# Column positions by broadcast transfer and two-block projection products, in place of selection products, in a convolution and deformable-convolution kernel

## The chip, the cores and the metric

The kernel runs on the 8 cores of one Trainium2 chip. Each core computes 8 of the 64 output channels for all 32 images; the cores exchange nothing. The metric is the device time of the slowest core, in microseconds (us), as the median of 3 runs.

## What is computed

The input is `x`, 32 images of 64 channels and 56 x 56 pixels. Two residual blocks follow one another:

```python
x = x + L0(_gn(x))     # group norm; 3x3 convolution with weights made per image from the pooled input
x = x + L1(_gn(x))     # group norm; deformable 3x3 convolution, then batch norm and relu
# L1, per pixel and tap k of 9:
om = conv3x3(x, w_off) + b_off                 # 27 channels: dy, dx, mask
py = dy + row + ky;  px = dx + column + kx     # where the tap samples
sampled = bilinear(x, py, px) * sigmoid(m)     # four neighbours; out of the image counts as zero
y = sum_k w[:, :, k] @ sampled_k + b
```

The kernel writes the bilinear weight of image column `c` for a tap at column position `px` as a tent, `relu(1 - |px - c|)`, and the same for rows. It projects first and samples afterwards: `z` holds, for each tap and each of the 8 own channels, the product of the 64 input channels with `w` at every pixel, image column on the partition. A sampling product then contracts the column tents `xw` with `z`, VectorE multiplies by the row tents `wy` and sums.

## The kernel before, in words

**Tiling.** Two images make a pair (16 pairs, `q`); a pair has 7 bands (`b`) of 8 rows. In the work on offsets the 128 partitions are 2 images x 2 column blocks of 28 columns x 32 rows: rows 0 to 8 of a group hold dx of the 9 taps, 9 to 17 dy, 18 to 26 the mask, one row holds ones and one the column number. `om` is this tile for one band, 128 x 224. On the side of `z` and `xw` the 32 partitions of a group are 32 image columns (0 to 31 for the left block, 24 to 55 for the right).

**Pipeline.** One flat loop of steps (`steps()`), one for each band, runs on every engine. In the step of band `g` of the whole run TensorE does: the sampling of `g` (8 slots, `h` = 0 to 7, half of the taps of a pair of rows in each; L583, 288 products), the projection of the row groups that band `g+1` needs (`project`, L537), the offset convolution of band `g+2` (`offset_tap`, L520), the turning of its offsets into pixel-on-partition form (`turn_offsets`, L548), the spreading of the column positions of band `g+1` (`spread`, L560) and the first block's convolution of a band two pairs ahead (`conv_tap`, L489). Between these lie the small products of the two norms and of the dynamic weights. Which slot an operation stands in is said by tables (`SPREAD_AT`, `DIST_AT`, `OFF_TAPS`, `CONV_TAPS` and so on); each engine runs its list strictly in order and waits on semaphores.

**Column positions before.** VectorE makes `om` (L998) and clamps it into `omx` (L1003). ScalarE rounds `omx` to float16 (`offset_high`, L754) and GpSimd computes the remainder (`offset_low`, L1259); both halves lie in `oh`. For each tap a product with the constant `sel` puts dx + column + tap - c on 32 partitions in the bank `Db` (18 products in five groups, L560). ScalarE takes the absolute value (`column_distance`, L785) and the tent (`column_tents`, L793), two taps at a time, into `xw`. `om` is also stored to DRAM (`offsets`, L374), for a general path that is entered only when an offset is large; it is not entered with these inputs.

**Projection before.** `bsp` is the normalised second input as float16, high part and remainder, 58 columns wide. For one image row, `project` runs 2 parts x 2 images x 2 column blocks, each product with 32 pixels as the stationary operand and the 72 columns of `w1` moving: 56 products for a group of 7 rows. There are 8 such groups for the 7 bands of a pair. The same `bsp` feeds the offset convolution, in part through the copy `bwin` with a shifted row (L349).

**Queues.** All transfers are issued by SyncE (SP), in order. In a step: four for `bwin`, four for `awin` (L337), and, in some steps of a pair, the load of a pair three ahead (L305), the store of `xn` (L364) or the eight stores of `x_own` (L369); then the wait for `om` and the store of the offsets (L374).

Of the kernel before, what the change touches and what calls it, by code (L numbers as in the profile page):

```python
# [21 lines left out]
BAND = 8  # L22
# [16 lines left out]
AW, BW, PADH = W + 2, W + 2, H + 2  # L39
# [13 lines left out]
ONE_ROW, PX_ROW = CH, CH + 1  # L53
TAP_PAIRS = ((0, 1), (2, 3), (4, 5), (6, 7), (8,))


def tap(k):
    return k // 3 - 1, k % 3 - 1


def tables():
    ident = np.eye(128, dtype=np.float32)
    grp = np.kron(np.eye(64, dtype=np.float32), np.full((2, 2), 0.5, np.float32))
    sel = np.zeros((2, 2, 32, TAPS, 2, BC), np.float16)
    ramp = np.zeros((2, 2, 32, BAND, BLK), np.float32)
    ramp[:, :, ONE_ROW] = 1
    for blk in range(2):
        ramp[:, blk, PX_ROW] = BLK * blk + np.arange(BLK)
        sel[:, blk, PX_ROW, :, blk] = 1
        for k in range(TAPS):  # L70
            sel[:, blk, k, k, blk] = 1
            sel[:, blk, ONE_ROW, k, blk] = tap(k)[1] - XOFF[blk] - np.arange(BC)
    sel_all = np.zeros((2, 2, 32, TAPS, 2, 64), np.float16)
    for img in range(2):
        sel_all[img, :, PX_ROW, :, img] = 1
        for k in range(TAPS):
            sel_all[img, :, k, k, img] = 1
            sel_all[img, :, ONE_ROW, k, img] = tap(k)[1] - np.arange(64)
# [8 lines left out]
                sel=sel.reshape(128, -1), sel_all=sel_all.reshape(128, -1), ramp=ramp.reshape(128, -1),  # L87
# [7 lines left out]
Z_OUT_AT = (1, 3)  # L95
RESIDUAL_AT = (0, 0, 0, 0, 0, 0, 0)
NORM1_AT, A_HIGH_AT = 3, (3, 7)
NORM2_AT, B_HIGH_AT = 0, (2, 5)
SIGMOID_AT = (3, 4)
GATE_AT, SPLIT_AT = 1, 2  # L100
SMALL_AT = (1, 4)
KERNELS_AT = 3
# [25 lines left out]
def build(nc, x, fc1t, fc2t, fc2b, cogt, w0t, wofft, boff, w1t, bias1, gamma, beta,  # L128
          ident_d, grp_d, sel_d, sel_all_d, ramp_d, rows_d, mix_d, tap_rows_d, image_rows_d, out):
    with ExitStack() as ctx:  # L130
# [6 lines left out]
        def sem(name):  # L137
# [12 lines left out]
        sel = sb("sel", [128, TAPS, 64], F16)  # L150
        sel_all = sb("sel_all", [128, TAPS, 128], F16)
        ramp = sb("ramp", [128, GPX])
        rows = sb("rows", [PXP, SPAN])
# [43 lines left out]
        oh = sb("oh", [128, 2, 2, GPX], F16)  # L197
        z = sb("z", [128, TAPS, OWN, ZROWS])
        dist = sb("dist", [128, 3, 2, GPX])
# [18 lines left out]
        Cv, Ob, Zp, Db = (bank(n) for n in ("Cv", "Ob", "Zp", "Db"))  # L218
# [5 lines left out]
                 "off_pe om_v omx_v oh_a oh_lo z_pe z_a pt_pe rel_v mask_a far_v abs_a tent_v wy_p "  # L224
# [1110 lines left out]
```

## Time and profile before

| | |
|---|---|
| median of 3 runs | 1867.05 us (1866.6 to 1883.13) |
| the profiled execution | 1880.71 us; span of its slowest core 1878.9 us |
| spans of the 8 cores in it | 1843.4 to 1878.9 us |
| busy share of the span | PE 86%, PEld 61%, DVE 80%, ACT 69%, POOL 36% |
| chain that ended last | PE 70%, issue 12%, DVE 9%, ACT 2% |
| DMA | 136.20 MB, mean 72 GB/s |

PE is TensorE's matrix products, PEld its weight loads, which run beside them; DVE is VectorE, ACT ScalarE, POOL GpSimd, SP the issuing queue. "Busy" is the time in which the engine has an instruction in execution; the chain is followed backwards from the last instruction, and "issue" in it is time in which an engine waited for nothing that the profile shows.

### The profile page before, as it was taken

To read this page: it belongs to the slowest core of one execution; us is meant where nothing else is said; L and a number is where in the kernel's file an instruction comes from. 1 tells how busy PE (TensorE), PEld (TensorE's weight loads), DVE (VectorE), ACT (ScalarE), POOL (GpSimd) and SP (SyncE) were. 2 spreads that over 40 slices of the span, in tenths; PEclk is the share of its full clock that TensorE was granted. 3 is DMA by queue.
4 is the path that set the end of the run, shared out by engine and by line. 5 is a ranking of instruction groups with operands and counts; after the bars stand their busy time and mean duration, and the time that the engine had idled before them with its cause. 6 is when DMAs were issued, how large, how long until landed. Compare 5 with 4: busy or idle time off the path is not lost.

```text
span 1878.9 us, 118939 instructions; the slowest of 8 cores (1843.4 to 1878.9 us)
## 1 busy us (share of the span) xinstructions
PE 1623.8 (86%) x53926; PEld 1140.9 (61%) x53926; DVE 1500.1 (80%) x2743; ACT 1298.2 (69%) x2280; POOL 678.0 (36%) x601
## 2 busy tenths in 40 slices
PE   4789999898889989889898998899899999887873
PEld 2456666566666666666666666666566666665652
DVE  6548888878888898878878887787878888777775
ACT  3468776777777777677777777677677778666652
POOL 6343343334333333333434333343334334222310
PEclk9879999899999999989999999999999999999885
DMA  5232232323223232222323222232222322211123
GB/s 153 56 105 58 68 90 57 86 59 89 59 68 88 60 88 61 76 70 69 88 58 89 63 84 64 67 81 62 84 55 68 91 69 57 61 44 54 43 57 100
DMA packets 113429, 136.20 MB, mean 72 GB/s; under 512 B 27345, under 2 KB 101521, under 8 KB 110869
## 3 DMA queue, kind: packets, MB, share of 16 engines
q1 hardware_dynamic: 112917, 128.52, 24.6%
q8 instruction: 426, 6.98, 1.7%
q14 instruction: 86, 0.70, 0.1%
HBM read 30.27 MB, written 44.96 MB: 40 GB/s over the span
## 4 chain that ended last, share of the span: by engine, by line
PE 70%; issue 12%; DVE 9%; ACT 2%; DVEq 0%; ACTq 0%
PE Vs L583 28%; PE Cv L489 15%; PE Ob L520 10%; PE Db L560 7%; PE Zp L537 4%; DVE prod L1035 4%; PE Ob L548 3%; PE Cv L462 1%; DVE yp L1044 1%; DVE dw L949 1%; PE Cv L451 1%; DVE rel L1011 1%; DVE dw L956 1%; DVE xa L965 1%; ACT dist L785 1%
## 5 line engine op out<-in xcount | busy, mean ns | idle before, releaser
L583 PE MATMUL Vs<-z,xw 32*56 32x48 f32 x32256 | 667.6, 220 | 105.5 <-issue 92.5
L583 PEld LDWEIGHTS Vs<-z,xw 32*56 32x56 f32 x32256 | 540.9, 132 | 310.0 <-issue 240.3
L1035 DVE TENSOR_TENSOR prod<-Vs,wy 120x432 f32<-120x432 f32 x896 | 507.5, 599 | 261.8 <-PE Vs L583 259.4
L785 ACT ACTIVATE dist<-Db 128x448 f32<-128x448 f32 (+1 forms) x560 | 280.9, 502 | 373.0 <-PE Db L560 368.4
L1044 DVE TENSOR_REDUCE yp<-prod 120x16 f32<-120x864 f32 x448 | 470.9, 1051 | 11.6
L489 PE MATMUL Cv<-asp,dw 128*64 128x448 f16 x2520 | 370.9, 375 | 10.6 <-DVE xa L965 4.5
L793 ACT ACTIVATE xw<-dist 128x448 f32<-128x448 f32 (+1 forms) x560 | 302.4, 540 | 17.8
L1250 POOL TENSOR_TENSOR bsp<-xn,bsp 64x784 f16<-64x784 f32 x128 | 211.9, 1655 | 275.9 <-ACT bsp L731 274.2
L520 PE MATMUL Ob<-bsp,woff 128*32 128x224 f16 x5376 | 233.6, 271 | 43.9 <-issue 43.4
L1239 POOL TENSOR_TENSOR asp<-xn,asp 64x784 f16<-64x784 f32 x128 | 207.7, 1623 | 171.8 <-ACT asp L731 165.7
L1259 POOL TENSOR_TENSOR oh<-omx,oh 64x224 f16<-64x224 f32 x224 | 135.8, 606 | 334.7 <-ACT oh L754 322.1
L1267 POOL TENSOR_TENSOR wy<-wy,mask 120x432 f32<-120x432 f32 x112 | 106.5, 951 | 371.2 <-DVE wy L1021 194.9
L560 PE MATMUL Db<-oh,sel 128*64 128x224 f16 x2016 | 211.4, 278 | 6.8 <-issue 3.7
L489 PEld LDWEIGHTS Cv<-asp,dw 128*64 128x64 f16 x2520 | 139.6, 112 | 104.1 <-issue 24.6
L520 PEld LDWEIGHTS Ob<-bsp,woff 128*32 128x32 f16 x5376 | 134.8, 97 | 74.0 <-issue 56.2
L731 ACT ACTIVATE asp<-xa,bi,sc 64x784 f16<-64x784 f32 x128 | 132.4, 1034 | 1.7
L731 ACT ACTIVATE bsp<-xa,bi,sc 64x784 f16<-64x784 f32 x128 | 132.4, 1034 | 1.6
L560 PEld LDWEIGHTS Db<-oh,sel 128*64 128x64 f16 x2016 | 80.8, 110 | 74.1 <-issue 57.3
L489 PE MATMUL Cv<-awin,dw 128*64 128x448 f16 x630 | 121.5, 379 | 1.7 <-issue 1.7
L754 ACT ACTIVATE oh<-omx 64x224 f16<-64x224 f32 x224 | 86.4, 386 | 36.6 <-DVE omx L1003 32.6
L537 PE MATMUL Zp<-w,bsp 128*32 128x72 f16 x7168 | 87.5, 202 | 16.7 <-issue 14.5
L520 PE MATMUL Ob<-bwin,woff 128*32 128x224 f16 x1344 | 96.4, 268 | 3.1 <-issue 3.1
(134 smaller groups left out, 1605.1 us busy)
## 6 DMA issues: line engine op xcount, KB each, us to landing
awin<-asp SPq DMA_DIRECT2D x448, 58.0 KB, 2.3
bwin<-bsp SPq DMA_DIRECT2D x448, 58.0 KB, 2.3
xa<-in_x SPq DMA_DIRECT2D x16, 1568.0 KB, 7.6
x<-xn SPq DMA_DIRECT2D x64, 392.0 KB, 3.4
offsets<-om SPq DMA_DIRECT2D x112, 112.0 KB
x_own<-xa SPq DMA_DIRECT2D x128, 24.5 KB
xa<-x_own SPq DMA_DIRECT2D x4, 784.0 KB, 10.3
out<-last_mem SPq DMA_DIRECT2D x8, 392.0 KB, 4.0
```

Of the source, the lines that this page charges most:

```text
L489: last = mm(bank[64 * i:64 * i + 64, 0:BPX], dw[:, q % 2, i, part, k * C:(k + 1) * C], pixels, start=(k + part == 0), stop=(k == TAPS - 1 ...
L520: last = mm(Ob[at:at + 32, 0:GPX], woff2[:, i, k, :] if paired else woff[:, k, part, :], pixels, start=(k + part == 0), stop=(k == TAPS - ...
L537: last = mm(Zp[at:at + 32, KO * r:KO * r + KO], bsp[:, i, 1 + ZG * j + r, col:col + BC], w1[:, part, :], start=(part == 0), stop=(part == 1))
L560: last = mm(Db[64 * i:64 * i + 64, GPX * n:GPX * n + GPX], sel[:, k, :], oh[:, g % 2, i, :], start=True, stop=True)
L583: last = mm(dst.rearrange("p (o k r) -> p o k r", o=OWN, k=TAPS)[:, :, k, :], xw[at:at + BC, g % 2, k, PXB * rp:PXB * rp + PXB], z[at:at + ...
L731: f(dst[lo:lo + 64, img, 1 + c * CROWS:1 + (c + 1) * CROWS, 1:1 + W], xa[lo:lo + 64, q % 3, c * CPX:(c + 1) * CPX].rearrange("p (r w) -> p ...
L785: f(dist[:, d % 3, :, :].rearrange("p a n -> p (a n)")[:, 0:n], Db[:, 0:n], ACT.Abs).then_inc(s["dist_a"], 1)
L793: f(xw[:, g % 2, first:first + n, :], dist[:, d % 3, 0:n, :], ACT.Relu, scale=-1.0, bias=1.0)\
L1035: v.tensor_tensor(prod[:, n % 2, i, :, :], Vs[u % 4][0:PXP, 0:m * OWN].rearrange("p (o m) -> p o m", o=OWN), wy[:, g % 2, 2 * rp + i, :, : ...
L1044: v.tensor_reduce(yp[:, q % 2, RPS * b + rp, :, :], prod[:, n % 2, :, :, :], AX.X, ALU.add)\
L1239: gp.tensor_tensor(asp[64 - lo:128 - lo, img, at, 1:1 + W], norm1_out(q, c)[lo:lo + 64, :].rearrange("p (r w) -> p r w", w=W), asp[lo:lo + ...
L1250: gp.tensor_tensor(bsp[64 - lo:128 - lo, img, at, 1:1 + W], xn2[lo:lo + 64, :].rearrange("p (r w) -> p r w", w=W), bsp[lo:lo + 64, img, at ...
```

## The change

Three things change, and the tables of slots with them.

1. `omx` becomes `om + place` on GpSimd (`positions`), where `place` holds column and tap number in the dx rows; the clamp, `offset_high`, `offset_low`, `oh`, `sel` and the 18 products of `spread` go. SyncE stores `omx` in place of `om`, waits for that store to land, and issues four transfers that read the 9 x 224 values of one group (8,064 bytes, contiguous in DRAM) once for each of its 32 partitions, into `dist`: 4 x 32 x 8,064 bytes = 1,032 KB for a band. ScalarE subtracts the column number as a bias inside the absolute value, three taps at a time.
2. `bsp` becomes 66 columns wide and holds the two blocks of 32 columns side by side, so that one product projects 64 positions: 28 products for a group of 7 rows. ScalarE and GpSimd write 896 values a row group and image in place of 784.
3. `turn_offsets` writes a bank of its own, `Tb` (the former `Db`). Offset taps no longer wait for the readers of the turned offsets, only for `om`.

```diff
-TAP_PAIRS = ((0, 1), (2, 3), (4, 5), (6, 7), (8,))
+PIECE = 3
+PIECES = TAPS // PIECE
-SPREAD_AT = {1: 0, 2: 1, 3: 2, 5: 3, 7: 4}
-DIST_AT = {1: 0, 2: 1, 3: 2, 5: 3, 7: 4}
-ROW_DIST_AT, ROW_TENT_AT, OFFSETS_AT, OFFSET_HIGH_AT, TURN_AT = 1, 1, 4, 7, 6
+DIST_AT = {4: 0, 5: 1, 6: 2}
+ROW_DIST_AT, ROW_TENT_AT, OFFSETS_AT, OFFSET_HIGH_AT, TURN_AT = 1, 0, 3, 7, 5
-OFF_TAPS = ((), (0, 3, 1), (4, 6), (2, 5, 7, 8), (), (), (), ())
+OFF_TAPS = ((0, 3), (1,), (4, 6, 2, 5), (7, 8), (), (), (), ())
-CONV_TAPS = ((), (), (), (), (), (0, 3), (1, 4), (6, 2, 5, 7, 8))
+CONV_TAPS = ((), (), (), (), (), (0, 3, 1), (4, 6), (2, 5, 7, 8))
...
# SyncE, for band g2, at the end of its step
-                    sp.wait_ge(s["om_v"], g2 + 1)
-                    sp.dma_start(om_d[g2], om[:, 0:GPX]).then_inc(s["om_st"], 16)
+                    sp.wait_ge(s["omx_p"], g2 + 1)
+                    sp.dma_start(om_d[g2], omx[:, :]).then_inc(s["om_st"], 16)
+                    if g2 >= 2:
+                        sp.wait_ge(s["xw_a"], PIECES * (g2 - 1))
+                    sp.wait_ge(s["om_st"], 16 * (g2 + 1))
+                    for grp_at in range(4):
+                        sp.dma_start(dist[32 * grp_at:32 * grp_at + 32, g2 % 2, :, :].rearrange("p k n -> p (k n)"),
+                                     om_d[g2, 32 * grp_at:32 * grp_at + TAPS, :].rearrange("k n -> (k n)").unsqueeze(0)
+                                     .broadcast_to([32, TAPS * GPX])).then_inc(dist_ld[g2 % 2], 16)
...
# TensorE, project
-                            for blk in range(2):
-                                at, col = 64 * i + 32 * blk, 1 + XOFF[blk]
-                                last = mm(Zp[at:at + 32, KO * r:KO * r + KO], bsp[:, i, 1 + ZG * j + r, col:col + BC],
-                                          w1[:, part, :], start=(part == 0), stop=(part == 1))
+                            last = mm(Zp[64 * i:64 * i + 64, KO * r:KO * r + KO], bsp[:, i, 1 + ZG * j + r, 1:1 + 2 * BC],
+                                      w1[:, part, :], start=(part == 0), stop=(part == 1))
...
# ScalarE
-                act.wait_ge(s["d_pe"], d + 1)
-                if d >= 3:
-                    act.wait_ge(s["xw_a"], d - 2)
-                f(dist[:, d % 3, :, :].rearrange("p a n -> p (a n)")[:, 0:n], Db[:, 0:n], ACT.Abs).then_inc(s["dist_a"], 1)
+                if j == 0:
+                    act.wait_ge(dist_ld[g % 2], 64 * (g // 2 + 1))
+                piece = dist[:, g % 2, PIECE * j:PIECE * j + PIECE, :]
+                f(piece, piece, ACT.Abs, bias=column[:, :]).then_inc(s["dist_a"], 1)
...
# VectorE, offsets
-                v.tensor_scalar(omx[:, :], om[:, 0:GPX], -W - 4.0, W + 4.0, ALU.max, ALU.min).then_inc(s["omx_v"], 1)
...
# GpSimd, in place of offset_low
+            def positions(g):
+                pool.wait_ge(s["om_v"], g + 1)
+                if g:
+                    pool.wait_ge(s["om_st"], 16 * g)
+                gp.tensor_tensor(omx[:, :], om[:, 0:GPX], place[:, :], ALU.add).then_inc(s["omx_p"], 1)
+                pool.wait_ge(s["omx_p"], g + 1)
```

**TensorE, a step in the middle of the run, from the projection into the offset taps, before** (Vs is sampling, Zp projection, Db spreading, Ob offsets; a float32 product stands once here and is recorded twice in the profile):

```order
L537 MATMUL Zp<-w,bsp 32x72 x56
L560 MATMUL Db<-oh,sel 64x224 x4
L583 MATMUL Vs<-z,xw 56x8x6 x16
L520 MATMUL Ob<-bsp,woff 32x224 x4
L520 MATMUL Ob<-bwin,woff 32x224 x4
L520 MATMUL Ob<-bsp,woff 32x224 x8
L520 MATMUL Ob<-bwin,woff 32x224 x4
L436 MATMUL Cv<-mv,grp 128x1
L560 MATMUL Db<-oh,sel 64x224 x4
L583 MATMUL Vs<-z,xw 56x8x6 x20
L520 MATMUL Ob<-bsp,woff 32x224 x12
```

**The same place with the change:**

```order
L546 MATMUL Zp<-w,bsp 64x72 x28
L531 MATMUL Ob<-bsp,woff 32x224 x4
L531 MATMUL Ob<-bwin,woff 32x224 x4
L531 MATMUL Ob<-bsp,woff 32x224 x4
L583 MATMUL Vs<-z,xw 56x8x6 x16
L531 MATMUL Ob<-bsp,woff 32x224 x4
L531 MATMUL Ob<-bwin,woff 32x224 x4
L583 MATMUL Vs<-z,xw 56x8x6 x20
L531 MATMUL Ob<-bsp,woff 32x224 x16
```

The groups of 4 spreading products are gone, the projection has half as many products, and the offset taps begin one slot earlier, right behind the first sampling slot.

**SyncE, one step without extra loads or stores, before** (in brackets what the first of a group waits for; `om_v` is VectorE's `om`, `cv_pe` TensorE's convolution, `off_pe` its offset taps):

```order
L349 DMA bwin<-bsp 64x464 [waits off_pe,b_hi]
L349 DMA bwin<-bsp 64x464 x3
L337 DMA awin<-asp 64x464 [waits cv_pe,a_hi]
L337 DMA awin<-asp 64x464 x3
L364 DMA x<-xn 128x784 [waits nrm2]
L374 DMA offsets<-om 128x224 [waits om_v]
```

**The same step with the change:**

```order
L354 DMA bwin<-bsp 64x528 [waits off_pe,b_hi]
L354 DMA bwin<-bsp 64x528 x3
L342 DMA awin<-asp 64x464 [waits cv_pe,a_hi]
L342 DMA awin<-asp 64x464 x3
L369 DMA x<-xn 128x784 [waits nrm2]
L379 DMA offsets<-omx 128x224 [waits omx_p]
L384 DMA dist<-offsets 32x2016 [waits om_st,xw_a]
L384 DMA dist<-offsets 32x2016 x3
```

Behind the store stands a wait for its own landing (`om_st`), and four large transfers; the windows of the next step are queued behind them.

## Rows read from the trace of the kernel before

**Rows 1.** The list of cores: span and mean granted TensorE clock.

```profile
core 4: 1878.9 us, clock 0.940
```

**Rows 2.** The page's chain, shares of the span by engine and line.

```profile
PE 70%; issue 12%; DVE 9%; ACT 2%; DVEq 0%; ACTq 0%
PE Vs L583 28%; PE Cv L489 15%; PE Ob L520 10%; PE Db L560 7%; PE Zp L537 4%; DVE prod L1035 4%; PE Ob L548 3%; PE Cv L462 1%; DVE yp L1044 1%; DVE dw L949 1%; PE Cv L451 1%; DVE rel L1011 1%; DVE dw L956 1%; DVE xa L965 1%; ACT dist L785 1%
```

**Rows 3.** Busy time by stretch: length, PE, PEld, DVE, ACT, POOL; then clock, DMA share, GB/s.

```profile
320.00:1415.00 1095.00, 985.90 (x33301) 695.61 (x33300) 911.21 (x1672) 796.25 (x1403) 409.57 (x366) 0.95 0.26 73
...
1700.00:1800.00 100.00, 81.17 (x3367) 62.66 (x3360) 77.69 (x132) 64.28 (x129) 27.64 (x30) 0.91 0.16 45
...
575.00:580.00 5.00, 3.88 (x102) 2.77 (x105) 2.40 (x8) 2.54 (x5) 0.95 (x1) 0.68 0.77 259
```

**Rows 4.** Timeline of SP, two successive input loads: start, length, line.

```profile
575.31 0.52 SPq L305 DMA_DIRECT2D xa<-in_x  x1
...
683.96 0.52 SPq L305 DMA_DIRECT2D xa<-in_x  x1
```

**Rows 5.** Waits: who for whom, us in total, times, longest us.

```profile
ACT dist L785 <- PE Db L560: 368.4, 326, 4.3
...
DVE prod L1035 <- PE Vs L583: 259.4, 214, 5.6
PEld Vs L583 <- issue: 240.3, 706, 4.2
...
PEld Vs L583 <- DVE prod L1035: 39.8, 142, 1.4
```

**Rows 6.** Timeline of TensorE, two successive steps, from their projection.

```profile
606.26 0.64 PE L537 MATMUL Zp<-w,bsp 128*32 128x72 f16 x56
...
621.27 0.64 PE L537 MATMUL Zp<-w,bsp 128*32 128x72 f16 x56
621.84 0.38 PE L560 MATMUL Db<-oh,sel 128*64 128x224 f16 x4
622.15 0.63 PE L583 MATMUL Vs<-z,xw 32*56 32x48 f32 x32
```

**Rows 7.** Instruction groups by form: busy us, mean ns | idle before, releasers.

```profile
L785 ACT ACTIVATE dist<-Db 128x448 f32<-128x448 f32 x448 | 240.9, 538 | 266.6 <-PE Db L560 264.8
...
L560 PE MATMUL Db<-oh,sel 128*64 128x224 f16 x2016 | 211.4, 278 | 6.8 <-issue 3.7 <-POOL oh L1259 1.6 <-ACT dist L785 0.7
...
L1259 POOL TENSOR_TENSOR oh<-omx,oh 64x224 f16<-64x224 f32 x224 | 135.8, 606 | 334.7 <-ACT oh L754 322.1
...
L754 ACT ACTIVATE oh<-omx 64x224 f16<-64x224 f32 x224 | 86.4, 386 | 36.6 <-DVE omx L1003 32.6
...
L537 PE MATMUL Zp<-w,bsp 128*32 128x72 f16 x7168 | 87.5, 202 | 16.7 <-issue 14.5 <-ACT z L764 1.2 <-ACT last_mem L799 0.2
...
L1003 DVE TENSOR_SCALAR omx<-om 128x224 f32<-128x224 f32 x112 | 46.2, 412 | 3.9
...
L785 ACT ACTIVATE dist<-Db 128x224 f32<-128x224 f32 x112 | 40.0, 357 | 106.4 <-PE Db L560 103.6
```

**Rows 8.** The page's DMA queues: packets, MB, share of 16 engines.

```profile
q8 instruction: 426, 6.98, 1.7%
```

**Rows 9.** Timeline of SP: the store of the offsets and the windows behind it.

```profile
615.01 0.33 SPq L374 DMA_DIRECT2D offsets<-om  x1
615.43 2.97 SPq L349 DMA_DIRECT2D bwin<-bsp  x4
...
620.76 2.98 SPq L337 DMA_DIRECT2D awin<-asp  x4
```

**Rows 10.** The page's DMA issues: count, KB each, median us to landing.

```profile
awin<-asp SPq DMA_DIRECT2D x448, 58.0 KB, 2.3
...
xa<-in_x SPq DMA_DIRECT2D x16, 1568.0 KB, 7.6
x<-xn SPq DMA_DIRECT2D x64, 392.0 KB, 3.4
```

More of the change, by code:

```diff
@@ L149, in build @@
         mix = sb("mix", [PX2, PX2])
-        sel = sb("sel", [128, TAPS, 64], F16)
         sel_all = sb("sel_all", [128, TAPS, 128], F16)
         ramp = sb("ramp", [128, GPX])
+        place = sb("place", [128, GPX])
+        column = sb("column", [128, 1])
         rows = sb("rows", [PXP, SPAN])
@@ L231, in build @@
         x_ld = [sem(f"x_ld{i}") for i in range(3)]
+        dist_ld = [sem(f"dist_ld{i}") for i in range(2)]
         awin_ld = [sem(f"awin_ld{i}") for i in range(2)]
@@ L291, in result_to, with two_blocks @@
             return y.rearrange("p (c r w) -> p c r w", c=YCH, r=2)[:, :, :, BLK * blk:BLK * blk + BLK]
+        def two_blocks(rows):
+            return bass.AP(rows.tensor, rows.offset,
+                           [rows.ap[0], [W, CROWS], [XOFF[1] - XOFF[0], 2], [1, BC]])
         def flat(t):
             return t[:, :, :, :].rearrange("p a k r -> p (a k r)")
-        NFIRST, NCONST = 8, 11 + 4 + 4
+        NFIRST, NCONST = 8, 12 + 4 + 4
         @block.sync
@@ L312, in _ @@
             loads = [(ident[:, :], ident_d), (mix[:, :], mix_d),
-                     (sel[:, :, :].rearrange("p k m -> p (k m)"), sel_d),
+                     (place[:, :], place_d), (column[:, :], column_d),
                      (sel_all[:, :, :].rearrange("p k m -> p (k m)"), sel_all_d), (ramp[:, :], ramp_d), (rows[:, :], rows_d),
@@ L545, in turn_offsets @@
                 pe.wait_ge(s["om_v"], g + 1)
+                if g:
+                    pe.wait_ge(s["far_v"], g)
+                    pe.wait_ge(s["mask_a"], g)
                 for rp in range(RPS):
                     for blk in range(2):
[L548 removed]
+                        last = mm(Tb[64 * blk:64 * blk + 64, 64 * rp:64 * rp + 64].rearrange("p (i m) -> p i m", i=2)[:, :, 0:CH],
                                   om[:, PXB * rp:PXB * rp + 64], offsets_of(blk), start=True, stop=True)
                 last.then_inc(s["pt_pe"], 1)
[L552 to L562 removed]
             def sample(q, b, rp, half):
@@ L605, in _ @@
                 for h in range(2 * RPS):
-                    if g1 is not None and h in SPREAD_AT:
-                        spread(g1, SPREAD_AT[h])
                     if is_pair(q):
@@ L733, in high, with b_blocks @@
                   scale=scale[lo:lo + 64, :], bias=bias[lo:lo + 64, :]).then_inc(signal, 1)
+            def b_blocks(q, c, img):
+                lo = 64 * img
+                f(bsp[lo:lo + 64, img, 1 + c * CROWS:1 + (c + 1) * CROWS, 1:1 + 2 * BC].rearrange("p r (b w) -> p r b w", b=2),
+                  two_blocks(xa[lo:lo + 64, q % 3, c * CPX:(c + 1) * CPX]), ACT.Identity,
+                  scale=sc2[lo:lo + 64, :], bias=bi2[lo:lo + 64, :]).then_inc(s["b_hi"], 1)
             def a_high(q, c, img):
@@ L745, in b_high @@
                     act.wait_ge(s["zeroed_p"], 3)
-                high(bsp, q, c, img, sc2, bi2, s["b_hi"])
-            def offset_high(g):
-                act.wait_ge(s["omx_v"], g + 1)
-                if g >= 2:
-                    act.wait_ge(s["d_pe"], len(TAP_PAIRS) * (g - 1))
-                for i in range(2):
-                    at = slice(64 * i, 64 * i + 64)
-                    f(oh[at, g % 2, i, :], omx[at, :], ACT.Copy).then_inc(s["oh_a"], 1)
+                b_blocks(q, c, img)
             def projected(q, j):
@@ L1280, in _ @@
                 if b in NORM2 and is_pair(q + NORM2[b][0]):
-                    b_low(q + NORM2[b][0], NORM2[b][1])
+                    b_low(q + NORM2[b][0], NORM2[b][1], 0)
                 if g2 is not None:
-                    offset_low(g2)
+                    positions(g2)
+                if b in NORM2 and is_pair(q + NORM2[b][0]):
+                    b_low(q + NORM2[b][0], NORM2[b][1], 1)
                 if b in NORM1 and is_pair(q + NORM1[b][0]):
@@ L1288 @@
 _ARGS = ["x", "fc1t", "fc2t", "fc2b", "cogt", "w0t", "wofft", "boff", "w1t", "bias1", "gamma", "beta",
-         "ident", "grp", "sel", "sel_all", "ramp", "rows", "mix", "tap_rows", "image_rows"]
+         "ident", "grp", "sel_all", "ramp", "place", "column", "rows", "mix", "tap_rows", "image_rows"]
 def kernel(x, L0_conv_fc1_w, L0_conv_fc2_w, L0_conv_fc2_b, L0_conv_cog_weight, L0_conv_weight, L1_conv_w_off,
```

116 lines of the change are left out of this document (44 added, 72 removed).

## The prediction

> **What bounds the kernel now.** I read the chain of waits first: 70% of it is TensorE's own work, 12% is time in which TensorE waited for nothing that the profile shows, 9% is VectorE; the largest lines are sampling 28%, convolution 15%, offset taps 10%, spreading (Db, L560) 7%, projection (Zp) 4% [rows 2]. Then the busy times over ten pairs in the steady part: of 1095 us PE is busy 985.90 (90%), DVE 911.21 (83%), ACT 796.25 (73%), POOL 409.57 (37%) [rows 3]. The length of a step comes from two successive loads of the input, which are 7 steps apart: 683.96 - 575.31 = 108.65 us, or 15.5 us a step [rows 4]. So a step holds about 14.0 us of PE, 12.9 of DVE, 11.3 of ACT and 5.8 of POOL. Last the waits: DVE waits 259.4 us in all for sampling, ACT 368.4 us for the spread positions, while the weight loads of sampling wait 240.3 us for "issue" and only 39.8 us for DVE [rows 5]. TensorE bounds the step, with VectorE 1.1 us behind it; ScalarE and GpSimd have room. The sum below is in microseconds a step, times 112 steps. It is made against the profiled execution (1880.7; its slowest core spans 1878.9 [rows 1]), which is 13.7 over the median of the three runs. I take the difference off the median, 1867.05.
>
> **Spreading products, removed.** Four of them move the next instruction by 622.15 - 621.84 = 0.31 us [rows 6], so the 18 of a step take 1.4. The chain gives 7% of 1878.9 / 112 = 1.2 [rows 2]. The busy time, 211.4 / 112 = 1.9 [rows 7], counts overlap with neighbours and is the upper bound. I take **1.3**.
>
> **Projection, half as many products.** A block of 56 takes 621.84 - 621.27 = 0.57 us [rows 6], 8 blocks in 7 steps: 0.65 a step, or 0.8 as busy time [rows 7]. The new 28 products move the same 72 columns each with twice the weights, and two can lie side by side where four did; that gives the same time if columns bound it and half if instructions do. No row has a 64-column product of this length; the nearest short ones are the spreading products, 0.08 us each [rows 6], which would make 28 of them 2.2 us, but they move 224 columns. Bounds: 0.3 gained to 0.3 lost. I take **0**.
>
> **Issue time.** 12% of the span is 225 us, 2.0 a step [rows 2]. A step records 288 + 60 + 18 + 64 + 30 + 16 and some 8 small products, 484; 50 go, 10%. The page shows 426 instruction packets of 6.98 MB [rows 8], 16 KB each. If these waits follow the number of instructions, 0.2 goes; if they follow how fast short products use instructions up, removing the slow spreading products (0.08 us each) gives nothing and may bring the waits closer together. I take **0.1**, between 0.3 lost and 0.5 gained. The Trainium skill (Runtime: NRT & Kernel Launch, Instruction fetch mechanics) says that fetching 16 KB blocks is mostly hidden behind execution; by that these waits would have another cause, nothing would go with the instructions, and the sum would be 0.1 a step smaller. The trace's packets agree with the block size; it doesn't show what the waits are for.
>
> **VectorE.** It loses the clamp, 46.2 / 112 = 0.4 [rows 7], and is left with 12.5. It isn't on the path itself, but it is what comes next. With 1.3 + 0.1 gone TensorE's step is 14.1, and VectorE's idle time falls from 2.6 to 1.6. TensorE waits for it 39.8 / 112 = 0.36 a step now [rows 5]; growing as the room shrinks this becomes 0.36 x 2.6 / 1.6 = 0.6, so **0.25** is given back.
>
> **ScalarE.** It loses the rounding, 86.4 / 112 = 0.8 [rows 7]. Distances and tents go from five pieces to three: 224 elements take 357 ns and 448 take 538 [rows 7], so 672 take about 720: the distances of a band cost 3 x 0.72 = 2.2 in place of 4 x 0.54 + 0.36 = 2.5, the tents about as much again, 4.4 together. With 896 for 784 elements in `bsp` ScalarE has about 10 of work a step. Worth 0 on the path while its inputs are there in time. GpSimd loses 135.8 / 112 = 1.2 and gains one sum of 224 elements (0.6 by the nearest row [rows 7]); also 0.
>
> **The transfers.** This is what must stay hidden. From the start of a step, `om` is ready at about 8: it was stored 8.75 behind the projection [rows 6, 9], 9.4 behind the step's start, and its taps now end about a slot and a half earlier. Add the sum on GpSimd 0.7, the store's issue 0.3 [rows 9], its landing 2.5 (58 KB take 2.3, 392 KB 3.4 [rows 10]), and the four transfers. By size 1,032 KB lie between 3.4 us (392 KB) and 7.6 (1,568 KB) [rows 10], 5.7; with four issues of 0.74 each, as the windows have [rows 9], I take 7. Then ScalarE's 4.4. That is 22.9, and the sampling of this band begins two steps after, at 28.7. There are 5.8 us of room. Once a pair the 7.6 us input load lies ahead on the same queues and may overrun it by 1.8, 23 us over 13 pairs at most; half the time it will have drained, and I take **0.05** a step. SyncE's own time in a step is 3.0 + 3.0 for the windows, 0.3, now a wait of 2.5 and 3.0 of issues, 11.8 of 14; the window for the next offset taps has a whole step of room. Cost **0**. If this cover goes, the first to be late is ScalarE's distance, then sampling.
>
> **Sum.** 1.3 + 0 + 0.1 - 0.25 - 0.05 = 1.1 us a step, 112 steps: 123 us. The first 21 steps without sampling gain nothing more. I round to 125: 1867 - 125 = **1742 us**, a step of 14.4. With the bounds of spreading (1.2 to 1.9), projection, issue and the give-back this runs from 1690 to 1785.
>
> **Rivals.**
> - *VectorE holds its present share.* Its instructions alternate with TensorE's through four banks, and the long stretch shows it 83% busy [rows 3]. If it can't exceed 83%, a step is 12.5 / 0.83 = 15.0, the gain 0.5 x 112 = 56 us, the time 1811. Against it: it waits mainly for sampling [rows 5].
> - *TensorE's clock falls.* In 1700:1800 PE is 81% busy and the granted clock 0.91, against 0.95 in the long stretch at 90% [rows 3]. More time at 0.5 of full speed, 0.18 in place of 0.10 of the time, loses 0.04 of a step, 0.57 us or 64 us in all: 1806. The Trainium skill (TensorE: Matmul & The Clock Gate, What you observe) says that throttled is the default and activity releases it; an engine that is relieved while VectorE sets the pace is exposed to it. The trace agrees in direction.
> - *More is gained.* The offset taps no longer wait for the turned offsets, and issue waits shrink by 0.5: a step of 13.8, 1680.
> - *The transfers disturb the instruction stream.* While an input load ran at 259 GB/s, PE was busy 3.88 of 5 us and the clock 0.68 [rows 3]. Each step now has two thirds of such a load. At 0.4 of stalls and 0.7 of lost clock a step, nothing is left: 1865.
> - *Slower: the four transfers pace the step.* 32 reads of the same 8 KB have no counterpart in the trace. With X for the four, the loop closes over two steps: 2T = 15.9 + X. At X = 12.8 it reaches 14.35; it decides against the change from X = 15.1, below 70 GB/s. At X = 17 a step is 16.45, 0.93 more than now: 1971. For it, only that the access is new; against it, 1,568 KB land in 7.6 us [rows 10].
> - *The projection slows instead.* If a 64-column product costs what a spreading product does, 2.2 in place of 0.57 a block, the block costs 1.9 a step more; 1.3 + 0.1 - 0.05 - 1.9 leaves 0.55 lost, 1929. Against it, 72 columns are a third of 224.
>
> **Chances.** Forecast 0.52; VectorE's share 0.16; clock 0.09; more gained 0.10; disturbed stream 0.06; slow transfers 0.05; slow projection 0.02. The range of 8 in 10 runs from 1690, which leaves out the better half of "more gained", to 1815, which takes in the first two rivals and leaves out the last three. A measurement can tell about 1% (19 us) from no change: faster by over 1% is 0.52 + 0.16 + 0.09 + 0.10 = 0.87, within 1% 0.06, slower 0.07.
>
> **What would show it.** Successive input loads about 101 us apart. L560's group for Db gone, DVE busy about 87% and PE 87 to 90% in the steady part. The chain with more DVE and issue still near 12%. `dist` landing well ahead of ScalarE's distance, so that ScalarE waits little on the transfer, and sampling hardly waits for `xw`. The projection's blocks at 0.5 to 0.65 us. Wrong it would be if ScalarE waits for `dist` in most steps, if the clock is under 0.92 in the steady part, or if VectorE's wait for sampling stays at 2.3 us a step (then TensorE didn't get faster).

## The result, and the profile after

The changed kernel takes 1919.85 us (median of 4 runs, 1912.75 to 1933.21), beside 1867.16 for the kernel before in the same series: a ratio of 1.028 (95% interval 1.021 to 1.035). It is slower by 53 us. I had forecast 125 us faster, 1742 us, with a range from 1690 to 1815; the measured time lies above it. The profiled execution took 1933.21; its slowest core spans 1931.4.

The list of cores of the changed kernel says most at one glance: span, then mean granted clock. [rows 1] has 0.940 for one core.

```profile
core 6: 1931.4 us, clock 0.856
die 0 (median of its cores): 1898.3 us, clock 0.868
die 1 (median of its cores): 1904.0 us, clock 0.866
```

The page's chain, to be held against [rows 2]. TensorE's own work went from 70% to 78% although it has fewer instructions, "issue" from 12% to 15%, VectorE from 9% to 4%. The spreading line is gone; convolution went from 15% to 19%, offset taps from 10% to 13%, although their products are the same as before.

```profile
PE 78%; issue 15%; DVE 4%; DMA 1%; ACT 1%; SPq 0%; POOL 0%; DVEq 0%; ACTq 0%; POOLq 0%
PE Vs L583 31%; PE Cv L501 19%; PE Ob L531 13%; PE Zp L546 4%; PE Tb L560 3%; PE Cv L474 3%; PE Vs L501 1%; PE Cv L463 1%; DVE prod L1022 1%; DMA dist<-offsets 1%; DVE st L883 1%; PE Zp L595 0%; DMA xa<-in_x 0%; DVE last_mem L1213 0%; PE Cv L452 0%
```

Busy time in the steady part (length, PE, PEld, DVE, ACT, POOL; clock, DMA share, GB/s), for [rows 3]. PE is idle for 143.7 of 1095 us, where it was 109.1. The clock fell from 0.95 to 0.86 and the DMA share doubled, from 0.26 to 0.54. Over the whole trace a core's clock stands at its lower level for 448 to 558 us, where it was 161 to 242.

```profile
320.00:1415.00 1095.00, 951.30 (x29046) 683.94 (x29046) 852.54 (x1558) 716.51 (x966) 373.67 (x289) 0.86 0.54 136
```

The waits, for [rows 5]. ScalarE waited 368.4 us for spread positions and now waits 25.5 for the transfers: they are in time. SyncE does wait for the store. What grew is "issue" before sampling, 240.3 to 321.0 for the weight loads and 92.5 to 157.2 for the products (rows of two engines, in which one stall can stand twice, so they aren't added up). VectorE waits longer for TensorE (259.4 to 296.4), and TensorE less for VectorE (39.8 to 20.0): VectorE isn't the bound.

```profile
PEld Vs L583 <- issue: 321.0, 640, 5.3
DVE prod L1022 <- PE Vs L583: 296.4, 191, 6.3
PE Vs L583 <- issue: 157.2, 123, 5.2
ACT dist L779 <- DMA dist<-offsets: 25.5, 11, 4.6
PEld Vs L583 <- DVE prod L1022: 20.0, 37, 1.8
```

The row of the products in the kernel before:

```profile
PE Vs L583 <- issue: 92.5, 108, 4.0
```

SyncE's wait for the store, in the changed kernel:

```profile
SPq L382 <- DMA offsets<-omx: 210.8, 110, 5.8
```

How one step loses its time is seen in three views of the same 20 us. First the timeline of SP: the band's four transfers are issued at 610.51.

```profile
610.51 2.10 SPq L384 DMA_DIRECT2D dist<-offsets  x4
```

Second, the timeline of TensorE around it: 43 sampling products take 0.74 us; then, behind 616.97, nothing for 2 us, released by nothing that the profile shows; and 3.5 us later 72 of them take 2.01 us, 28 ns each in place of 17 to 18.

```profile
607.80 0.74 PE L583 MATMUL Vs<-z,xw 32*56 32x48 f32 x43
...
616.45 0.52 PE L583 MATMUL Vs<-z,xw 32*56 32x48 f32 x23
618.96 0.45 PE L583 MATMUL Vs<-z,xw 32*56 32x48 f32 x17 [2.00 <-issue]
...
622.53 2.01 PE L583 MATMUL Vs<-z,xw 32*56 32x48 f32 x72
```

Third, the stretches. While the transfers fill the DMA engines (share 1.02) TensorE is fully busy at full clock, 2.4 GHz, and its products are no slower (40 sampling products in 0.73 us at 613.92 as at 610.00); then it is busy 0.50 of 2.50 us; then it works at a mean clock of 0.61, which is most of the time at the lower level, 1.2 GHz.

```profile
611.50:616.50 5.00, 5.00 (x174) 3.48 (x174) 4.97 (x10) 1.80 (x4) 3.07 (x2) 1.00 1.02 221
616.50:619.00 2.50, 0.50 (x31) 0.38 (x27) 2.28 (x5) 2.48 (x4) 0.57 (x1) 1.00 0.69 150
619.00:626.50 7.50, 7.50 (x179) 5.72 (x181) 5.88 (x15) 4.75 (x7) 2.86 (x3) 0.61 0.26 85
```

The trace's records of single packets suggest what the 2 us are. The transfers' own packets ran from 611.51 to 616.62. An instruction packet (16 KB, queue q8) started at 610.38 and the next only at 616.44, as the transfers drained; it ended at 617.74, and TensorE went on 1.2 us later. That is the pattern of the whole trace. Of TensorE's 166 to 184 idle times over 0.4 us on a core of the kernel before, 126 to 146 end 1 to 2 us after such a packet has ended; in the changed kernel 154 to 173 of 178 to 197. A moment picked at random lies in such a place with a chance of only about 0.2. All idle times over 0.4 us add up to 191 to 209 us a core before and 276 to 298 after, of which 137 to 155 and 227 to 259 end in that place; those of over 2 us number 16 to 22 and 39 to 49. So "issue" is mostly TensorE waiting for its own program. The Trainium skill (Runtime: NRT & Kernel Launch, Instruction fetch mechanics) calls the crossing of a 16 KB boundary mostly hidden; these counts differ from it, and the measurement decides.

### The profile page after: what moved, and what is told of

Read it like the earlier page. It is cut to its first block, busy times and chain, and to the rows that moved or that the text cites. A ratio compares the mean times of both kernels' runs of the same rounds, so it can differ in the third digit from the quotient of the medians.

```text
span 1931.4 us, 106401 instructions; the slowest of 8 cores (1875.6 to 1931.4 us)
## 1 busy us (share of the span) xinstructions
PE 1595.0 (83%) x48326; PEld 1147.8 (59%) x48326; DVE 1451.2 (75%) x2631; ACT 1197.0 (62%) x1608; POOL 638.9 (33%) x489
## 3 DMA queue, kind: packets, MB, share of 16 engines
q1 hardware_dynamic: 134565, 247.79, 51.3%
## 4 chain that ended last, share of the span: by engine, by line
PE 78%; issue 15%; DVE 4%; DMA 1%; ACT 1%; SPq 0%; POOL 0%; DVEq 0%; ACTq 0%; POOLq 0%
PE Vs L583 31%; PE Cv L501 19%; PE Ob L531 13%; PE Zp L546 4%; PE Tb L560 3%; PE Cv L474 3%; PE Vs L501 1%; PE Cv L463 1%; DVE prod L1022 1%; DMA dist<-offsets 1%; DVE st L883 1%; PE Zp L595 0%; DMA xa<-in_x 0%; DVE last_mem L1213 0%; PE Cv L452 0%
## 5 line engine op out<-in xcount | busy, mean ns | idle before, releaser
L583 PE MATMUL Vs<-z,xw 32*56 32x48 f32 x32256 | 694.8, 230 | 169.0 <-issue 157.2
L583 PEld LDWEIGHTS Vs<-z,xw 32*56 32x56 f32 x32256 | 580.2, 143 | 362.0 <-issue 321.0
L1022 DVE TENSOR_TENSOR prod<-Vs,wy 120x432 f32<-120x432 f32 x896 | 524.2, 599 | 297.9 <-PE Vs L583 296.4
L1236 POOL TENSOR_TENSOR bsp<-xn,bsp 64x896 f16<-64x896 f32 x128 | 233.3, 1823 | 306.2 <-ACT bsp L735 294.8
L531 PE MATMUL Ob<-bsp,woff 128*32 128x224 f16 x5376 | 281.2, 295 | 54.6 <-issue 54.3
L779 ACT ACTIVATE dist<-dist,column 128x672 f32<-128x672 f32 x336 | 282.7, 841 | 25.5 <-DMA dist<-offsets 25.5
L760 ACT ACTIVATE z<-Zp 128x504 f32<-128x504 f32 x128 | 81.1, 634 | 303.9 <-PE Zp L546 303.5
L786 ACT ACTIVATE xw<-dist 128x672 f32<-128x672 f32 x336 | 256.5, 763 | 10.7
L1246 POOL TENSOR_TENSOR omx<-om,place 128x224 f32<-128x224 f32 x112 | 74.3, 663 | 302.1 <-issue 290.6
L735 ACT ACTIVATE bsp<-xa,bi,sc 64x896 f16<-64x896 f32 x128 | 144.3, 1127 | 1.7
L560 PEld LDWEIGHTS Tb<-ident,om 128*64 128x64 f32 x1792 | 89.9, 168 | 33.3 <-issue 19.4
L773 ACT ACTIVATE rel<-rel 120x432 f32<-120x432 f32 x112 | 63.1, 563 | 71.0 <-DVE rel L998 69.5
L546 PE MATMUL Zp<-w,bsp 128*64 128x72 f16 x3584 | 90.6, 205 | 18.5 <-issue 18.5
```

The costliest lines, as they stand in the source:

```text
L531: last = mm(Ob[at:at + 32, 0:GPX], woff2[:, i, k, :] if paired else woff[:, k, part, :], pixels, start=(k + part == 0), stop=(k == TAPS - ...
L546: last = mm(Zp[64 * i:64 * i + 64, KO * r:KO * r + KO], bsp[:, i, 1 + ZG * j + r, 1:1 + 2 * BC], w1[:, part, :], start=(part == 0), stop=( ...
L560: last = mm(Tb[64 * blk:64 * blk + 64, 64 * rp:64 * rp + 64].rearrange("p (i m) -> p i m", i=2)[:, :, 0:CH], om[:, PXB * rp:PXB * rp + 64] ...
L583: last = mm(dst.rearrange("p (o k r) -> p o k r", o=OWN, k=TAPS)[:, :, k, :], xw[at:at + BC, g % 2, k, PXB * rp:PXB * rp + PXB], z[at:at + ...
L735: f(bsp[lo:lo + 64, img, 1 + c * CROWS:1 + (c + 1) * CROWS, 1:1 + 2 * BC].rearrange("p r (b w) -> p r b w", b=2), two_blocks(xa[lo:lo + 64 ...
L779: f(piece, piece, ACT.Abs, bias=column[:, :]).then_inc(s["dist_a"], 1)
```

## Experiments

The theory after this reading (A): the transfers' traffic delays the instruction packets, TensorE stands still, and the clock then falls. Rivals: the wait of SyncE for the store, which puts the windows behind it late (B); the new projection; the place or the bunching of the transfers. Every kernel was timed beside the kernel before on its chip; ratios are to that. All profile figures are of one execution, and those of waits of its slowest core.

| run | ratio (95%) | clock of the two dies (medians of four cores each) | TensorE "issue" before sampling: PEld, PE, us |
|---|---|---|---|
| before | 1 | 0.943, 0.945 | 240.3, 92.5 |
| changed | 1.028 (1.021-1.035) | 0.868, 0.866 | 321.0, 157.2 |
| e1 projection alone | 0.960 (0.956-0.965) | 0.948, 0.952 | 190.0, 51.0 |
| e3 changed, no transfers | 0.900 (0.893-0.907) | 0.944, 0.945 | 262.3, 109.2 |
| e14 changed, half the bytes | 0.982 (0.978-0.986) | 0.887, 0.892 | 306.1, 144.6 |
| e2 before + unused transfers | 1.116 (1.111-1.120) | 0.815, 0.866 | 295.2, 129.1 |

**The parts alone.** e1 has only the wide projection, e3 is the change without the transfers beyond the first two bands (its output differs), e2 has the transfers on top of the kernel before, into a tile that nobody reads. The cuts of code here and below are shortened.

```
e1  - for blk in range(2): ... mm(Zp[at:at + 32, ...], bsp[..., col:col + BC], w1, ...)
    + mm(Zp[64 * i:64 * i + 64, ...], bsp[..., 1:1 + 2 * BC], w1, ...)
e3  - for grp_at in range(4):
    + for grp_at in range(4 if g2 < 2 else 0):
    (ScalarE's wait before its first distance is for the first transfers alone)
e2  + sp.wait_ge(s["om_st"], 16 * (g2 + 1)); if g2: sp.wait_ge(spare_ld, 64 * g2)
    + for grp_at in range(4): sp.dma_start(spare[32 rows], om_d[g2, 9 rows, broadcast 32]).then_inc(spare_ld, 16)
```

> The kernel before with only the projection changed (66-column bsp, 64 positions a product, 28 products a row group), spreading products and slot tables as before. Theory A (the broadcast transfers hold back TensorE's instruction packets and so idle it and lower its clock): this part has no transfer of its own and 3584 products fewer, so 0 to 40 us faster, 1830 to 1867, clock 0.93 to 0.95. Theory B (the new projection products are the slow part): about 50 us slower, 1920, with blocks of over 1.2 us where there were 0.57. Theory C (fewer products leave TensorE idle more often and its clock falls, whatever the transfers do): a little slower, 1870 to 1890, clock under 0.93.

> The kernel before with the four broadcast transfers of each band added behind the store of the offsets, into a spare tile that nothing reads; all work on the engines as before. Theory A: the transfers alone do the harm. TensorE's stalls without a named cause grow by 100 us or more and the clock falls to 0.88 or below: 1980 to 2080 us. Theory C: TensorE does all its former work, so the clock stays at 0.94 and the time at 1867 to 1890 (only SyncE is busier).

> The changed kernel without the broadcast transfers beyond the first two bands: ScalarE works on what is in dist, so the column tents are not those of the reference from the third band on. Everything else as changed, the store of the offsets and the wait for it too. Theory A: with the transfers gone the gain that I forecast for the engines appears, 1720 to 1780 us, clock 0.93 to 0.95, stalls without a cause at about 12% of the span. Theory C: the clock stays at 0.87 and the time within 20 us of the changed kernel, 1900 to 1920. Theory B: still about 50 us over what Theory A says, 1790 to 1830.

Measured: 1806.3, 2104.6 and 1692.4 us, beside 1884.3 for the kernel before on this chip. The transfers alone cost 220 us (2104.6 lies above theory A's range). Without them the changed kernel gains 192, more than I had forecast for it (1692.4 lies below A's range). And the projection, which I had put at nothing and A at 0 to 40, gains 78 by itself.

The same two kernels, changed and e3, show that the packets are delayed. Both store the offsets in every step, and in the changed kernel the transfers follow that store by some 3 us. From 3 to 7 us behind the store's issue, over the 112 steps, 104 to 111 instruction packets start on a core of e3 and 51 to 68 in the changed kernel. TensorE's idle times (over 0.4 us) that end 9.5 to 12.5 us behind it add up to 31 to 45 us a core in e3 and 112 to 138 in the changed kernel. That difference is most of what its idle time has grown by: e3 has 170 to 194 us a core in all, the changed kernel 276 to 298. And the clock's time at its lower level is 170 to 200 us a core in e3 and 448 to 558 in the changed kernel.

The groups of the projection, of e1 and of the changed kernel, for [rows 7]: half the products, 85.7 and 90.6 us of busy time where it was 87.5.

```profile
L539 PE MATMUL Zp<-w,bsp 128*64 128x72 f16 x3584 | 85.7, 201 | 5.5 <-issue 3.0 <-ACT z L772 0.9 <-ACT last_mem L807 0.2
```

```profile
L546 PE MATMUL Zp<-w,bsp 128*64 128x72 f16 x3584 | 90.6, 205 | 18.5 <-issue 18.5
```

A block of the new 28 products takes 0.65 us (timeline at 614.59), the old 56 took 0.64 [rows 6], so the product term of zero was right. The gain is in the other column: the wait of the sampling weights for "issue" falls from 240.3 [rows 5] to 190.0, TensorE's idle time over 0.4 us from 191 to 209 us a core to 159 to 170, and the clock of the steady part rises from 0.95 to 0.98. There are 32 instructions a step fewer, 398 packets for 426 [rows 8]. That the number of instructions is the reason isn't shown: e3, with 382 packets, has fewer still, and waits 262.3 us for "issue", more than e1 and more than before. In e1, too, only 76 to 95 of 141 to 156 idle times end 1 to 2 us after a packet. Which instructions stand where seems to count as well as how many there are.

The steady part of e3 and of e2, for [rows 3]:

```profile
320.00:1415.00 1095.00, 995.64 (x33902) 722.89 (x33894) 987.61 (x1823) 834.23 (x1125) 437.02 (x338) 0.97 0.30 84
```

```profile
320.00:1415.00 1095.00, 969.95 (x29316) 674.32 (x29312) 795.54 (x1469) 703.07 (x1236) 359.33 (x325) 0.82 0.50 122
```

From e3 to the changed kernel busy PE falls from 995.64 to 951.30, 4%, and the clock from 0.97 to 0.86, 11%; together 15%, and the two ratios stand 14% apart (1.028 / 0.900). The row of e2 is of core 0, whose mean clock is lower than on the other die (see the last section); on core 6 of the other die, of nearly the same span (2111.4 us), the same stretch has PE 950.89 and clock 0.86, and the waits for "issue" are 323.9 and 158.6. VectorE reaches 90% in e3: it never was the wall of 83% that one rival made of it. One thing of e3 is open: its tents have other values than they should, and whether the values matter to the time wasn't measured. e2, whose output is right, gives the transfers nearly the same price a step as e3 beside the changed kernel, 2.2 and 2.3 us.

**In smaller portions, or elsewhere.** If the length of a burst made the harm, pieces at several places should remove it. e4 issues two of the four transfers one step later behind the offset windows; e7 puts one at each of four places; e5 cuts each into three of 84 KB at the old place; e10 lets ScalarE issue all four at the end of its step, on a queue of its own.

```
e4  - four transfers of g2 behind the store
    + two of g2 behind the store; two of g1 behind offset_window(...)
e7  + one of g2 behind the store; of g1 one after each half of offset_window, one within conv_window
e5  + for j in range(PIECES): for grp_at in range(4): sp.dma_start(dist[..., 3 taps], om_d[g2, 3 rows, ...])
e10 - sp: wait xw_a, wait om_st, four transfers      + act, behind masks(g2): the same lines
```

> The changed kernel with two of the four transfers issued one window later (behind the four bwin transfers of the next step), so that the 1,032 KB go in two bursts of 516 KB. Theory A, if a packet waits for the end of a burst: stalls over 2 us become rare and the clock rises, 1840 to 1890 us. Theory A', if what counts is the bytes and not the burst: within 15 us of the changed kernel, 1905 to 1935. Theory C: the same, 1905 to 1935.

> The changed kernel with the same 1,032 KB of a band in twelve transfers of 84 KB (three taps of one group each) in place of four of 252 KB. The issues, 0.4 to 0.5 us each, then last about as long as the transfers, so little is queued ahead of an instruction packet at any moment. Theory A (a packet waits for what is queued ahead of it): long stalls of TensorE go back to the number of the kernel before, clock 0.92 or more, 1700 to 1780 us, unless SyncE's 5 us more of issues a step make the distances late (then ScalarE waits for dist). Theory A' (the bytes count, however they are cut): 1900 to 1940, as the changed kernel.

> The changed kernel with its four transfers at four places of SyncE's list: one behind the store, one behind each half of the bwin transfers, one behind the first half of the awin transfers. Theory A: each burst is 258 KB, half of those of the version in two halves, so its loss halves again: 1760 to 1830 us, clock over 0.90. Theory A': as the version in two halves, 1855 to 1885.

> The changed kernel, with the four transfers of a band issued by ScalarE at the end of its step instead of by SyncE behind its store; SyncE waits for no landing and no buffer of dist, and the transfers go through another queue. Theory A, the bytes cost fetched instructions and clock wherever they are issued: 0.98 to 1.01 of the changed kernel's own time of before over after (a ratio to the kernel before of 1.01 to 1.035). Theory B, the wait on SyncE is a good part of it: a ratio to the kernel before of 0.96 to 1.00. Transfers that meet the products of the convolution windows at a worse place could also add 1%.

Measured: e4 1869.8, ratio 0.993 (0.990-0.996); e7 1894.6 beside 1901.1, no difference that can be told; e5 2052.3, 1.079 (1.070-1.088); e10 1985.4, 1.060 (1.054-1.067). Halving the bunch is worth some 3% against the changed kernel's 1.028, though these ratios weren't taken on one chip: about a quarter of the way down to e3's 0.900. e4 lies in its range of 1840 to 1890. Four places give no more than two, and e7 missed both of its ranges, 1760 to 1830 and 1855 to 1885. But in these two the transfers also begin to come late: ScalarE waits 78.0 us for them in e4 (its profiled execution took 1888.3) and 121.6 in e7, where the changed kernel has 25.5. So e7 can't tell exactly how much is in the bunching. That most of it is not can be read from TensorE's idle time over 0.4 us, 253 to 273 us a core in e4 and 237 to 284 in e7, beside 276 to 298 in the changed kernel and 170 to 194 in e3.

```profile
ACT dist L790 <- DMA dist<-offsets: 121.6, 57, 5.6
```

e10 missed both of its ranges: SyncE waits for no landing and it got worse, at clocks of 0.79 to 0.86. That speaks against B; why this place is worse isn't settled.

e5 fails for a reason of its own. Its chain names SyncE and the store; twelve issues a band don't fit into a step of SyncE, and the transfers come late:

```profile
SPq 65%; DMA 18%; issue 7%; PE 5%; ACT 2%; DVE 2%; POOL 0%; DVEq 0%; ACTq 0%; POOLq 0%
```

```profile
ACT dist L782 <- DMA dist<-offsets: 425.3, 110, 8.3
...
PEld Vs L586 <- ACT xw L789: 282.3, 95, 8.6
...
PEld Vs L586 <- issue: 179.6, 495, 3.8
```

This is the failure that I had described as "the transfers pace the step", and e5 therefore doesn't decide between its two theories. Here 425.3 us of ScalarE stand where the changed kernel has 25.5.

**Which part of the transfers costs.** All of these are e2 with one thing changed (e8 and e6 also wait for the last transfer before the program ends).

```
e8  32 -> 16 partitions in each transfer (half the bytes)
e6  32 -> 24 partitions in each transfer (three quarters)
e9  each transfer [32 partitions, 16 elements], 2 KB
e11 om_d[g2 - 1] instead of om_d[g2], so the wait is for the band before
e12 - om_d[g2, ..., broadcast 32]    + x_d[g2 // BANDS, 32 rows of their own, 0:TAPS * GPX]
e13 - om_d[g2, ..., broadcast 32]    + ramp[32 rows, broadcast over 9 taps], a tile on the chip
```

> The kernel before with the unused transfers at half the bytes (16 partitions of each group of 32, one 8,064-byte piece for each of the 16 queues of a transfer in place of two). With the whole bytes it lost 220 us. Theory A: a burst half as long delays fewer packets and each by less, so well under half the loss: 20 to 90 us, clock 0.90 or more. Theory A': half the loss, 100 to 120 us.

> [...] If packets are spread over all engines, about 2000 to 2100.

> The kernel before, with the same store, wait and four unused transfers per band, but each only 2 KB (32 partitions of 64 bytes) in place of 252 KB. The unused transfers at full size gave a ratio of 1.116, at half the bytes 1.074; a straight line through the two leaves 1.03 at no bytes. Theory A, the bytes are the cost: 1.000 to 1.010, 1885 to 1910 us. Theory B, a good part is the wait for the store's landing and four more issues on SyncE, behind which the windows of both convolutions are loaded late: 1.03 (1.02 to 1.05), and the waits of SyncE for the store stay about where they were.

> The kernel before with the four unused transfers per band at full size, but reading the rows of the band before, which have long been stored, so that SyncE does not wait for this band's store. Theory A, bytes: 1.10 to 1.12 as with the wait. Theory B, the wait on SyncE: 1.07 to 1.09.

> The kernel before with four unused transfers per band of the same size (252 KB, 8,064 bytes to each partition), but each partition reads a row of its own of the input in memory, where the broadcast reads one row 32 times over. Theory A, bytes through the DMA engines and memory are the cost: 1.10 to 1.13, as the unused broadcasts (1.116 and 1.126). Theory B, it is the reading of one place by 32 packets at once: the cost falls by more than half, 1.00 to 1.05, and the packets of 8,064 bytes get shorter.

> The kernel before with four unused transfers per band that write the same 252 KB each, but read them from a constant tile on the chip's own buffer, in 9 pieces of 896 bytes per partition; memory is not read. Theory A1, the DMA engines' time is what the instruction packets wait for: 1.10 or more, since short pieces cost an engine more time for a byte. Theory A2, reading from memory is what they compete for: 1.00 to 1.04.

| run | ratio (95%) | DMA engines' time above before, us |
|---|---|---|
| e9 tiny | 1.004 (1.000-1.007) | 3 |
| e6 24 of 32 partitions | 1.074 (1.066-1.082) | 402 |
| e8 16 of 32 partitions | 1.074 (1.065-1.082) | 456 |
| e12 distinct rows | 1.105 (1.100-1.110) | 530 |
| e2 full | 1.116 (1.111-1.120) | 538 |
| e11 no wait | 1.126 (1.116-1.137) | 534 |
| e13 source on chip | 1.094 (1.086-1.102) | 596 |

The last column is the share of q1 on the page times the span, less the same of the kernel before (24.6% of 1878.9 = 462). For e2 and e8 the rows (queue: packets, MB, share of 16 engines; spans 2119.2 and 2041.2) are:

```profile
q1 hardware_dynamic: 134421, 244.15, 47.2%
```

```profile
q1 hardware_dynamic: 127253, 186.35, 45.0%
```

Four readings. Wait, store and issues without bytes cost 0.4% (e9, as A expected), and the bytes without the wait cost as much as with it or a little more (e11, just above A's range): B is out as the main cause. Reading one row 32 times is not the point, distinct rows cost 1.105 (e12). Nor is memory: with the source on the chip, reads from it fall to 30.27 MB and 1.094 remains (e13, just under A1 and far from A2's 1.04).

```profile
q1 hardware_dynamic: 249109, 244.15, 51.3%
...
HBM read 30.27 MB, written 44.96 MB: 36 GB/s over the span
```

And half the bytes don't halve the loss: e8 lost 139 us, and both of its ranges, 20 to 90 and 100 to 120, were too low. That looked odd until the engines' time was set beside it: in e8 a packet of 8,064 bytes takes 776 to 821 ns (medians of the eight cores) where it takes 594 to 601 in e2, so half the bytes are still 85% of the added time. In e6 the packets take 600 to 605 ns, and three quarters of the bytes are 75% of the added time. Most often 12 of its transfers' packets are in flight at once, where e2 has 16. That suggests that it loads 12 engines, not 16; the loss is there all the same, 1.074, and 2039.7 us lies in the range of 2000 to 2100 for instruction packets spread over all engines. On which engines those packets do go, the trace doesn't tell. The losses follow this time roughly (none at 3, 7.4% at 402 and 456, 10 to 13% at 530 to 538), with e13 below the line: its 896-byte pieces take the most time and cost less. What is left as the cause is the occupation of the DMA engines that the instruction packets use too. That the packets are delayed while the transfers run is measured (changed kernel against e3); that it is the engines' time rather than the bytes that delays them is argued from these totals. All these transfers also write into the chip's own buffer, and no run took the writing away or moved the instruction packets elsewhere.

**The same in the changed kernel.** e14 fills 16 of each 32 partitions after the first two bands.

> The changed kernel, but after the first two bands the transfers fill only 16 of each 32 partitions with new positions (the rest keep old ones, so the output differs): half the bytes. With no transfers this kernel came to 0.900, with all of them to 1.028. If the cost is in line with the bytes: 0.964. If it goes as in the unused transfers, where half the bytes made 64 per cent of the cost: 0.98. If the number of transfers or their waits were the cost: 1.01 to 1.03.

Measured: 1867.5, ratio 0.982. Of my three figures 0.98 is met; the line through the bytes (0.964) is not. Its engines' time is 48.9% of 1867.0 = 913 us, the changed kernel's 51.3% of 1931.4 = 991, and e3's 28.6% of 1690.8 = 484: 85% of the added time for half the bytes again, and 64% of the loss.

**What is best.** e1, at 0.960, is faster than both kernels. No version with the transfers came near it.

## Why the prediction failed

Step lengths first, from the starts of two input loads ten pairs (70 steps) apart: before 350.09 and 1458.11, 15.8 us; e1 340.74 and 1398.31, 15.1; e3 334.07 and 1310.30, 13.9; changed 358.93 and 1498.05, 16.3; e2 376.87 and 1638.99, 18.0. I had expected 14.4. So the changed kernel is 0.5 us a step slower where I had 1.1 faster; the steps below say where the 1.6 are.

- **The transfers, put at 0.05 us a step, are the step that failed.** e2 measures 18.0 - 15.8 = 2.2 on top of the kernel before, and the changed kernel against e3 16.3 - 13.9, some 2.3. I had asked one question of them, whether they land in time, and answered it rightly: ScalarE waits 25.5 us for them in all. I hadn't asked, in the sum, what else goes through the same engines. The 0.05 was too small even by its own working, since half of 23 us is 0.1 a step. The row that hinted at the real cost was in my hands: 5 us of an input load with PE busy 3.88 and the clock 0.68 [rows 3]. I made a rival of it, "the transfers disturb the instruction stream", priced at 1.1 a step and given 0.06. The mechanism was this one; its price was half of the 2.2 measured, and its chance much too low for something that each of 112 steps would repeat.
- **Issue, put at 0.1 gained (bound 0.5).** e1 takes 32 instructions from a step and gains 0.7 at unchanged product time. I had written "if these waits follow the number of instructions, 0.2 goes". More than that went here, with the clock up from 0.95 to 0.98. But they don't simply follow the number, as e3's longer waits show. These fit the other half of my sentence better, that removing the slow spreading products brings the waits closer together; that isn't tested by itself, since e3 has the new tables of slots too.
- **Projection, put at 0.** Right for the products: 0.65 for 0.64 us a block. The rival with slow products is excluded.
- **Spreading, 1.3.** Not measured alone. e3 gains 1.9 a step in all; less e1's 0.7 that leaves 1.2 for spreading and everything else but the transfers. The sum fits, and so this term is consistent with 1.3 and no more.
- **VectorE's give-back, 0.25.** In e3 VectorE is 90% busy and has 10% of the chain; the give-back is inside the 1.2 and can't be told apart. In the changed kernel it doesn't matter, with VectorE at 78%.
- **The clock.** The rival had it fall because VectorE sets the pace and TensorE idles. It fell, to 0.86, but behind waits for the program; without the transfers it stays at 0.97 in the steady part. So the clock fell as this rival said, for a reason that it didn't name. What it quotes of the Trainium skill (TensorE: Matmul & The Clock Gate) stands in the section What's actually happening; the trace agrees with it in so far as the lower level follows TensorE's idle time, as at 620.61 behind the 2 us without work.
- **SyncE, put at 0.** e9 confirms it at four issues (0.4%); e5 shows where it ends, at twelve.

The transfers missed by 2.2 and issue by some 0.6 the other way, which leaves the 1.6; the lost clock is part of the 2.2. Of what I said would show it wrong, two came: the clock under 0.92, and VectorE's wait for sampling at 296.4 / 112 = 2.6 a step. ScalarE's wait for `dist` did not.

## What to carry to other kernels

A transfer that lands in time isn't free when the bounding engine runs through hundreds of short instructions a step: here only about half as many packets of its program started while the transfers ran. Before moving work from a product to a DMA, look up a stretch of the trace in which the DMA share is near 1 and read TensorE's busy time and clock there and in the 10 us behind it; then multiply by the number of steps. That gives a size to reckon with, not a tested forecast. And don't put a cut in the number of instructions at nothing: half as many projection products at equal columns gained 4% here.

## What the runs showed of the hardware

- Most of TensorE's idle times over 0.4 us end 1 to 2 us after a 16 KB instruction packet has ended (changed 154 to 173 of 178 to 197 a core, before 126 to 146 of 166 to 184, e1 76 to 95 of 141 to 156). All idle times over 0.4 us sum to 159 to 170 us a core in e1, 191 to 209 before, 276 to 298 in the changed kernel, 247 to 315 in e2 and 289 to 318 in e12.
- Fewer instruction packets start while large transfers run: 51 to 68 in the changed kernel, 104 to 111 in e3, in the same 4 us of 112 steps.
- A broadcast of one row in memory to 32 partitions is as fast as a read of distinct rows: 8,064-byte packets take 578 to 584 ns in the changed kernel, 589 to 598 with distinct rows (e12), 594 to 601 in e2 (medians of each core). A band's four transfers take 5.7 us from first to last packet in the changed kernel and in e2, 5.9 in e12.
- The same packets to 16 of 32 partitions take 776 to 821 ns (e8) and 684 to 775 (e14), so here half the partitions save far less time than bytes. To 24 of 32 they take 600 to 605 (e6), and time and bytes go together.
- In the profiled executions of e2, e10 and e11 the clock of one die has a third value beside full and half speed: 0.81, for 727 us on core 0 of e2 and 652 us on core 0 of e10; core 4 of e2 and core 5 of e10, on the other die, have none of it. The spans of the two dies are within 1%, and another run of e10 took as long (1981.9 us) with 0.84 to 0.85 on all cores. So the low means there (0.82 for e2, 0.79 for e10) say little on the transfers. What brings the third value is open.
- Clock and stalls go together but not in step: e10 has about as much idle time over 0.4 us as the changed kernel (257 to 331 us a core beside 276 to 298) and takes 3% longer by the ratios. Its clock stands longer at half speed, 559 to 627 us a core on the die without the third value beside 448 to 558. Why is open.
